# A graph network on one core: all of a second try's edits, and in the fine ranking a copy under the mask

**Profile.** The page is one execution under the profiler, slowest core; times in us unless marked ns, Lnnn a source line. Parts: engine busy times, 40 slices in busy tenths (PEclk is TensorE's granted clock), DMA queues, the critical chain, the costliest instruction groups (busy, mean ns, idle before and its releaser), DMA issues. The chain is left out here.

```text
span 27475.0 us, 550610 instructions
## 1 busy us (share of the span) xinstructions
PE 16950.8 (62%) x127548; PEld 14089.8 (51%) x127549; DVE 13569.5 (49%) x35418; ACT 10252.3 (37%) x24621; POOL 19970.1 (73%) x21441
## 2 busy tenths in 40 slices
PE   1010625887777776433333577777777777778777
PEld 0000304775223776333333577677677677677677
DVE  8202335887998555122222455455455455455455
ACT  0000003554333444333333344444444444444444
POOL 4777777775776776677777677777777777777776
PEclk6555655555999666555555799899899899899899
DMA  3113126888112443111211222222222222222222
GB/s 124 29 48 96 27 36 176 258 257 163 29 29 40 125 125 105 23 26 26 26 26 26 53 69 69 66 69 69 66 69 69 66 69 69 66 69 67 68 69 65
DMA packets 3124509, 2078.16 MB, mean 76 GB/s; under 512 B 2037027, under 2 KB 2626117, under 8 KB 3116263
## 3 DMA queue, kind: packets, MB, share of 16 engines
q1 hardware_dynamic: 2077064, 1025.08, 16.0%
q0 software_dynamic: 736448, 837.95, 12.7%
q10 hardware_dynamic: 309664, 203.36, 2.4%
HBM read 1645.31 MB, written 419.35 MB: 75 GB/s over the span
## 5 line engine op out<-in xcount | busy, mean ns | idle before, releaser
L2183 POOL DMA_INDIRECT e_got<-round_table,e_ring x9384 | 8970.4, 956 | 3137.2 <-issue 3002.4
L2434 DVE SCALAR_TENSOR_TENSOR e_spread<-e_ring,e_nodes,e_got 128x128 f32 x18816 | 5526.6, 353 | 5656.7 <-SPq L2149 3054.9
L2316 PE MATMUL e_outer_ps<-e_ring,e_spread 128*128 x37632 | 5697.1, 299 | 2837.8 <-DVE e_spread L2434 2770.6
L2316 PEld LDWEIGHTS e_outer_ps<-e_ring,e_spread 128*128 128x128 f32 x37632 | 5023.9, 208 | 3387.3 <-issue 3385.2
L2211 ACT ACTIVATE e_outer<-e_outer_ps 128x516 f32<-128x516 f32 x4704 | 2828.4, 601 | 6573.9 <-PE e_outer_ps L2316 6497.2
L1129 POOL DMA_INDIRECT g_got<-second_table,g_index x3232 | 3081.3, 953 | 931.6 <-issue 742.6
L1996 PE MATMUL g_sums<-g_load,g_hot 128*128 128x64 f32 x6464 | 1567.1, 424 | 2561.6 <-DVEq L2028 2539.7
L2327 PE MATMUL e_turn_ps<-ident,e_outer 128*128 128x128 f32 x18816 | 3043.0, 288 | 0.0
L1996 PEld LDWEIGHTS g_sums<-g_load,g_hot 128*128 128x128 f32 x6464 | 1438.9, 328 | 2689.8 <-issue 2667.4
L2222 ACT ACTIVATE e_turned<-e_turn_ps 128x512 f32<-128x512 f32 x4704 | 2785.4, 592 | 76.4 <-PE e_turn_ps L2327 67.1
L2327 PEld LDWEIGHTS e_turn_ps<-ident,e_outer 128*128 128x128 f32 x18816 | 2414.0, 151 | 0.4
(11 more groups left out here) (426 smaller groups left out, 23573.8 us busy)
## 6 DMA issues: line engine op xcount, KB each, us to landing
e_ring<-edges_by_node SPq DMA_DIRECT2D x2346, 272.0 KB
e_got<-round_table,e_ring POOLq DMA_INDIRECT x9384
edge_hidden<-h_hidden ACTq DMA_DIRECT2D x404, 256.0 KB, 4.0
a_inner<-edge_hidden SPq DMA_DIRECT2D x404, 256.0 KB
g_got<-second_table,g_index POOLq DMA_INDIRECT x3232, 2.3
edges_by_dst<-pad ACTq DMA_DIRECT2D x16, 2020.0 KB, 36.5
edges_by_src<-pad ACTq DMA_DIRECT2D x16, 2020.0 KB, 50.5
f_big<-edges_by_dst SPq DMA_DIRECT2D x16, 2020.0 KB
```

What stands on the lines that cost most here:

```text
L2183: g_.indirect_dma_start(got[:, u, :], None, k.round_table, bass.IndirectOffsetOnAxis(ap=index, axis=0)).then_inc(landed[q], 16)
L2316: last = t_.matmul(outer_ps[:, to:to + FULL], spread[n % 4][:, x, :], ring[:, bass.ds(at[x], 1), 0:FULL].rearrange("p a f -> p (a f)"), st ...
L2434: last = v.scalar_tensor_tensor(spread[n % 4][:, x, :].rearrange("p (j i) -> p j i", j=NEAR), ends.unsqueeze(2).to_broadcast(wide), nodes[ ...
```

**Timings so far.**

| what | value |
|---|---|
| runs, us | 27521.31, 27460.13, 27464.16 (median 27464.16) |
| the profiled execution, us | 27476.8, its span 27475.0, mean granted clock 0.743 |
| busy, of the span | PE 62%, DVE 49%, ACT 37%, POOL 73% |
| chain that ended last | POOL 24%, issue 14%, DMA 4%, the other engines 0% |
| DMA | 2078 MB moved, mean 76 GB/s |

**Task.**

```
h = relu(layernorm(x));  x = x + harmonic(h)        # layer 0
h = relu(layernorm(x));  x = x + attention(h)       # layer 1
h = relu(layernorm(x));  x = x + gating(h)          # layer 2
h = relu(layernorm(x));  x = x + edge_conv_gru(h)   # layer 3

harmonic:  Y = 16 real spherical harmonics of edge_attr_3
           agg[n] = sum over edges into n of h[src] x Y;  out = agg @ W + b
attention: 4 heads; score(src) + score(dst), leaky relu, softmax over the
           edges of one src, sum of h[dst] weighted, times w, mean of heads
gating:    h1 = fcnn_a(h), h2 = fcnn_b(h) (32 -> 128 -> 32); s = sigmoid(e)
           agg[n] = sum s * h2[other end] / (1e-7 + sum s), both directions
           out = h + relu(norm(h1 + agg))
edge conv: state = relu(h @ lin0 + b); w_e = 32 x 32 matrix of each edge's
           relu(e @ en1 + b) (128 words) @ en2
           6 times: m = relu(sum over edges into n of state[src] @ w_e + bias)
                    state = GRU(m, state)
```

**Patch.**

- Preparation and placing: the first networks' weights are loaded four times, `wa` and `lin` become block diagonals of four blocks; `select` is built on ACT, its memsets stand in the mask loop; the pads come after that on ACT's queue.
- Fine ranking: L802 and L803 give way to one copy under the mask.
- `project_nodes` (both uses): four blocks are transposed at once, without POOL's copy, and multiplied with the block diagonal; the loop is written out.
- `harmonic_layer`: ACT flattens a chunk before its one-hots; SP's last load of `key_words` goes to ACT's queue at the start of `attention_maxima`, where DVE waits for it at turn 7 instead of 5.
- Nine of the 101 turns of the edge scatter leave `attention_layer`: one at the end of `harmonic_layer`, one in `project_nodes("sc")`, one in `attention_tables`, one at the end of `attention_maxima`, three in `attention_output`, two in `node_networks`, each with its loads on SP's queue. In `attention_layer` SP's loop has bodies of 11 turns, ten of them with the scatter's loads.
- `attention_output`: two buffers of each array, groups overlapped, written out.
- `node_networks` computes the second network alone, in pieces of four blocks; the first goes into `gating_layer`, as 12 pieces on PE, ACT and DVE, one behind each eight turns of the first direction.
- `edge_conditioned_layer`: the state lies in `k.H`; `flat` holds all groups; transposes and copies of the state run at the start of a round, the relu of group 0 on ACT and those of groups 1 to 6 on POOL at its end.

The core of the diff:

```diff
# place_edges
+            act.wait_ge(blank, 2)
+            grid = [NB, NB, P]
+            a_.activation(select[0:NB, :, :], k.ident[0:NB, 0:NB].unsqueeze(2).to_broadcast(grid), ACT.Copy).then_inc(picked, 1)
+            a_.activation(select[HALF:HALF + NB, :, :], k.ident[HALF:HALF + NB, HALF:HALF + NB].unsqueeze(2).to_broadcast(grid),
+                          ACT.Copy, scale=float(P)).then_inc(picked, 1)
...
-            step(v.tensor_copy(select[0:NB, :, :], k.ident[0:NB, 0:NB].unsqueeze(2).to_broadcast(wide)))
-            step(v.tensor_scalar(select[HALF:HALF + NB, :, :], k.ident[HALF:HALF + NB, HALF:HALF + NB].unsqueeze(2).to_broadcast(wide),
-                                 float(P), None, ALU.mult))
-            step(v.memset(rank[:, :], 0.0))
+                if b == NB // 2:
+                    dve.wait_ge(cast, 1)
+                    v.memset(select[:, :, :], 0.0).then_inc(blank, 1)
+                    v.memset(pieces[:, :], 0.0).then_inc(blank, 1)
+                    step(v.memset(rank[:, :], 0.0))
             dve.wait_ge(counted, NB)
...
# refine_rank
-        step(v.tensor_tensor(along, along, mask[n % 2], ALU.mult))
-        step(v.tensor_tensor(place[:, :], place[:, :], along, ALU.add))
+        step(v.copy_predicated(place[:, :], mask[n % 2].bitcast(I32), along))
...
# project_nodes
+            def multiply(t):
+                pe.wait_ge(flattened, t + 1)
+                for u, (c, n) in enumerate(QUADS[t * BANK:(t + 1) * BANK]):
+                    at = t * 512 + u * NEAR * width
+                    last = nc.tensor.matmul(product[:, at:at + n * width], flat[0:n * D, c * P:(c + 1) * P],
+                                            rhs[0:n * D, 0:n, :].rearrange("p j w -> p (j w)"), start=True, stop=True)
+                last.then_inc(multiplied, 1)
+
+            for t in range(banks):
+                for c, n in QUADS[t * BANK:(t + 1) * BANK]:
+                    last = nc.tensor.transpose(turned_ps[0:n * D, c * P:(c + 1) * P],
+                                               src[:, c * NEAR:c * NEAR + n, :].rearrange("p j f -> p (j f)"), k.ident[:, :])
                 last.then_inc(turned, 1)
-                pe.wait_ge(flattened, g + 1)
-                pe.wait_ge(sunk, g + 1)
-                for j in range(G):
-                    last = nc.tensor.matmul(product[:, j * width:(j + 1) * width], flat[:, j * P:(j + 1) * P],
-                                            rhs, start=True, stop=True)
-                last.then_inc(multiplied, 1)
+                if t:
+                    multiply(t - 1)
+            multiply(banks - 1)
...
# harmonic_layer
+            for i in range(k.spare[0]):
+                for q in range(Q):
+                    sp.wait_ge(stored[q], 16 * (i + 2))
+                    load_inner(k, sp, i, q, first=i == 0)
             keys = k.edges[0].rearrange("(p t) w -> p t w", p=P)
             with nc.allow_non_contiguous_dma(reason="the first words of rows are read"):
-                for done, at in ((k.first_keys_in, slice(0, k.AHEAD)), (k.keys_in, slice(k.AHEAD, k.NT))):
...
+                    act.wait_ge(flipped, c + 1)
+                    nc.scalar.activation(turned[q % 2][0:D, :], turned_ps[:, :], ACT.Copy).then_inc(flat, 1)
                     act.wait_ge(free, c + 1)
                     one_hot_away(k, s, c, hot[q], near)
-                    act.wait_ge(flipped, c + 1)
-                    nc.scalar.activation(turned[q % 2][0:D, :], turned_ps[:, :], ACT.Copy).then_inc(flat, 1)
...
# new
+def load_inner(k, sp, i, q, first=False):
+    c = i * Q + q
+    if not first:
+        sp.wait_ge(k.scattered[q], i * (16 * U))
+    sp.dma_start(k.inner[q][:, :, 0:EH], k.hid_dram[:, bass.ds(c * (U * EH), U * EH)].rearrange("p (u f) -> p u f", u=U)
+                 ).then_inc(k.inner_in[q], 16)
+    sp.dma_start(k.inner[q][:, :, EH:EROW], k.tail_dram[:, bass.ds(c * (U * TAIL), U * TAIL)].rearrange("p (u f) -> p u f", u=U)
+                 ).then_inc(k.inner_in[q], 16)
+
+
+def scatter_inner(k, pool, i):
+
+    for q in range(Q):
+        pool.wait_ge(k.inner_in[q], i * 32 + 32)
+        pool.sem_inc(k.scattering, 1)
+        for u in range(U):
+            to = k.inner[q][:, u, E_TO:E_TO + 1].bitcast(I32)
+            k.nc.gpsimd.indirect_dma_start(k.fine_rows, bass.IndirectOffsetOnAxis(ap=to, axis=0),
+                                           k.inner[q][:, u, :], None).then_inc(k.scattered[q], 16)
+
+
+def spare_turns(k, place):
+
+    first = sum(k.spare[:place]) if place < 4 else k.TURNS - sum(k.spare[place:])
+    return range(first, first + k.spare[place])
...
# attention_maxima
+            keys = k.edges[s].rearrange("(p t) w -> p t w", p=P)
+            with nc.allow_non_contiguous_dma(reason="the first words of rows are read"):
+                act.dma_start(k.key_words[:, k.AHEAD:k.NT, :], keys[:, k.AHEAD:k.NT, 0:4]).then_inc(k.keys_in, 16)
...
# attention_layer
+            with sp.Fori(0, AWAY) as b:
+                for x in range(SPAN - 1):
+                    turn(b * SPAN + x, b * (SPAN - 1) + (x + EARLY))
+                turn(b * SPAN + (SPAN - 1))
+            for i in range(AWAY * SPAN, k.TURNS):
+                turn(i, i - AWAY + EARLY)
...
+            each_turn(pool, EARLY, k.TURNS - LATE, lambda i: scatter_inner(k, pool, i))
...
# node_networks, gating_layer
+def network_inner(k, ps, flat, n, unit):
+
+    j, blocks = unit
+    c = blocks[0] // NEAR
+    return k.nc.tensor.matmul(ps[:, 0:len(blocks) * P], k.w2in[j * D:(j + 1) * D, n, :],
+                              flat[j * D:(j + 1) * D, c * P:(c + len(blocks)) * P], start=True, stop=True, tile_position=(j * D, 0))
+
+
+def network_outer(k, ps, inner, n, unit):
+
+    for u in range(len(unit[1])):
+        last = k.nc.tensor.matmul(ps[:, u * D:(u + 1) * D], inner[:, u * P:(u + 1) * P], k.w2out[:, n, :], start=True, stop=True)
+    return last
...
+            def multiply(x, _):
+                network_inner(k, inner_ps, k.flat, 0, units[x]).then_inc(hidden, 1)
+                pe.wait_ge(inner_made, x + 1)
+                if x and [x] != pieces[-1][1:]:
+                    pe.wait_ge(taken, x)
+                network_outer(k, outer_ps[:, outer_at(x)], inner, 0, units[x]).then_inc(done, 1)
...
# edge_conditioned_layer
+                pool.wait_ge(added, (r + 1) * IG + 1)
+                pool.sem_inc(started, 1)
+                for g in range(1, k.NG):
+                    at = slice(g * G, (g + 1) * G)
+                    g_.tensor_scalar(flat_rows[:, at, :, :], by_block[:, at, :, :], k.conv_b[:, 0:1], 0.0, ALU.add, ALU.max).then_inc(r_rest, 1)
...
+                for g in range(k.NG):
+                    act.wait_ge(r_turned, r * k.NG + (g + 1))
+                    a_.activation(flat[D:W, g * G * P:(g + 1) * G * P], turned_ps[g % 2][0:D, :], ACT.Copy).then_inc(r_flat, 1)
...
-                flatten(0)
+                a_.activation(flat_rows[:, 0:G, :, :], by_block[:, 0:G, :, :], ACT.Relu, bias=k.conv_b[:, 0:1]).then_inc(r_first, 1)
                 for g in range(k.NG):
-                    if g + 1 < k.NG:
-                        if g >= 1:
-                            act.wait_ge(r_done, r * k.NG + g)
-                        flatten(g + 1)
...
# build
+            k.inner = [sb(f"a_inner{q}", [P, U, EROW]) for q in range(Q)]
+            k.spare = (1, 1, 1, 1, 3, 2)
```

441 lines of the change are left out of this document (252 added, 189 removed).

**Effect.** Run time went down by 1.7%.

The changed kernel takes 27013.21 us (median of 4 runs, 27006.75 to 27018.49) beside 27462.15 us for the kernel before (4 runs, 27458.30 to 27521.31): 0.9831 of the time, 95% interval 0.9814 to 0.9848. The profiled span is 27016.7 us instead of 27475.0, so 458.3 us are gone where the sum had 559. The result lies inside the range, 108 us above the predicted time.

A forecast was written before the change was run, and what follows sets the result against it. POOL's 20,590 indirect DMA issues at 1.2667 us were taken as the bound, leaving gaps and two slow stages to win. Terms -10 - 22 - 150 - 49 - 185 - 106 - 30 - 7 = -559 gave 26,905 us, range 26,810 to 27,070.

The forecast's parts named there:

- Harmonic layer, -150: Harmonic layer: flattening before the one-hots ends the ACT and PE ring, POOL becomes nearly the bound: 2214.8 to 2065 us, -150.
- rival (1): Harmonic layer stays slow because landings, at 0.94 DMA load, hold POOL's gathers: +60 to +150 us; chance 0.14.
- The copy, -22: Fine ranking: one masked copy instead of L802 and L803 stretches POOL's issues less, half of 47 us, less 2: -22.
- Rival (4): Fine ranking: masked copy stretches POOL as much as the pair, or the pair doesn't stall descriptor generation: +22 us; chance 0.10.
- From harmonic layer to maxima, -49: Gap before the maxima: four-block projection and earlier node-table store, with three scatter turns added, 142.5 to 93.5 us: -49.
- Attention layer and output, -291: Attention layer loses nine scatter turns and a landing wait, -185; attention output and node networks shorten by overlap and halving, -106.
- rival (2): Attention layer doesn't shorten because DVE's near_rows waits are the transfer's own, not the queue's: up to +185 us; chance 0.06.
- Second projection, -30: Projection ahead of the rounds: 7 x 5.87 us, mostly waiting for PE, become some 11: -30.
- rival (3): Maxima: the moved key words, 2816 KB in 16-byte pieces, slow them by +20 to +60 us; chance 0.08.
- Preparation, -10: Preparation and placing: scan some 14 us earlier, extra loads and copies give some 4 back: -10, bounds -14 and 0.
- Rounds, -7: Six rounds: group period stays 2.69 us, only the first group comes about 1.1 us earlier a round: -7, bounds -12 and +34.
- rival (5): Rounds: POOL's relu is slow, each us beyond 2.69 an instruction costs 36; at 18 us the gain is gone; chance 0.03.

**Why the prediction was right, and where its sizes were off.**

**Harmonic layer, -150: right in mechanism and size.** -152.7, and one edit alone gives -148. POOL became the bound at 2062.1 / 1616 = 1.276 us an issue, as worked out; rival (1), that landings hold it, is out.

**The copy, -22: right, a little small, and by another sum.** Alone it gives -28. The 47 us that the prediction gave to both L802 and L803 belong to the issues that start under L802 alone. In each kind a second issue starts under L803 and ends behind the mask L766; this is one (timeline before):

```profile
3613.96 1.84 DVE L803 TENSOR_TENSOR f_place<-f_place,f_big 128x1616 f32<-128x1616 f32 x1
3615.07 1.89 POOL L966 DMA_INDIRECT edges_by_src<-s_rows,s_to  x1 [0.30 <-issue]
```

Added up over the 33 kinds of the trace, what such issues take beyond 0.956 us is 47.4 us under L802 and 31.0 under L803; after, the issues under the copy have 46.9, and the second ones are gone. The copy thus holds POOL as long as L802 did, and the 47 were not halved: what went is the other 31. Rival (4) is out in both its forms.

**From harmonic layer to maxima, -49: -33.6.** The mechanism holds, but the gap takes 108.9 us where its terms made 93.5: 34.6 to the end of the first turn (27 in the sum), 30.1 to the end of the second (26), 39.7 for the tables, the store and the third (14 + 22.5). The turns lie beside other work less than was reckoned. Two of POOL's waits in the gap are these (POOL's timeline after; in the second row the turn's loads are late):

```profile
6442.64 1.01 POOL L1381 DMA_INDIRECT edges_by_node<-a_inner  x1 [10.48 <-issue]
...
6476.78 0.97 POOL L1381 DMA_INDIRECT edges_by_node<-a_inner  x1 [10.02 <-DMA a_inner<-edge_tails]
```

Another 19.7 us follow ahead of the third turn, whose loads stand behind the store of the node table. So the second and third turn cost in the gap what they save later; without them it takes 69.1 us.

**Attention layer and output, -291: -260.5.** POOL still sets the pace: the 1472 scatters in the layer take 1883.8 us, and 1868.0 with the relu on ACT, where 1865 was forecast; rival (2) is out. DVE's wait for `near_rows` fell from 413.1 to 213.5 us (waits after, in the layer: us in total, times, longest us). That fits the assumption that SP's queue was its cause, but no run took the queue apart.

```profile
DVE a_score L1779 <- DMA a_got<-near_rows: 213.5, 154, 2.7
```

Of the missing 30.5, 16.5 are the scatters' slower pace (back with the relu on ACT). Another 8 lie behind the layer, where the two blocks with their five turns take 131.4 us and not 123 (229.0 less 106): POOL waits 6.2, 8.1 and 11.8 us at the three block borders, and against the run without late turns the five bring 81.9 of 101.3. What is left, some 6, isn't traced.

**Second projection, -30: -35.4.** **The key words:** the maxima are 8.3 us longer, less than half of the 20 at which rival (3) begins; ACT was held 0.76 us by the issue. Still it is rival (3) in small, as far as the trace tells: the key words take 119.7 us to land (the last number, from the list of DMA issues after), and in the first 112 us the loss is complete, with the 81st gather 8.4 us later behind the first than in the trace before. No run moved this load alone.

```profile
key_words<-edges_by_src ACTq DMA_DIRECT2D x1, 2816.0 KB, 119.7
```

**Preparation, -10: -0.7.** The scan came 5.6 us earlier and not 10, since the memsets were not hidden in the mask loop. That gain was then spent where the prediction had named the danger and priced it at nothing: the pads lie beside the tile table's two transfers, 6.3 us by the run with the pads first.

**Rounds, -7: +17.** The sign of being wrong that the prediction named, a round border above 47 us, is there: 51 us. The step that failed is "the group period of 2.69 us stays". Two of its parts were mis-sized. POOL's relu is 3.264 us an instruction where about 1 was expected, past the 2.69 from which rival (5) counts; by its price that is (3.264 - 2.69) x 36 = 21 us. And the transposes that were moved to the start of a round had filled PE's time ahead of the gate products. In PE's timeline, first before, then after, the first 14 products take 1.83 us either way, but after the change 1.54 us of idle time stand ahead of them, and all further groups take 3.36.

```profile
17347.98 1.70 PE L2403 MATMUL e_outer_ps<-ident,e_state 128*32 128x128 f32 x14
17350.52 1.83 PE L2418 MATMUL e_turn_ps<-rgru,e_flat 65*128 65x128 f32 x14 [0.83 <-ACT e_flat L2271]
```
```profile
16873.03 1.83 PE L2582 MATMUL e_turn_ps<-rgru,e_flat 65*128 65x128 f32 x14 [1.54 <-ACT e_flat L2458]
16875.46 3.36 PE L2582 MATMUL e_sum_ps<-rgru,e_flat 65*128 65x128 f32 x14 [0.60 <-POOL e_flat L2366]
```

The windows of the state update, first before, then after, show the granted clock (before the last two numbers) at 0.93 and 0.57; after, it is 1.00 up to 16875 us, in the first group, and 0.50 behind that:

```profile
17348.50:17371.50 23.00, 17.11 (x144) 15.26 (x142) 12.48 (x34) 18.92 (x28) 0.00 (x0) 0.93 0.17 27
```
```profile
16872.00:16897.00 25.00, 21.43 (x98) 20.00 (x98) 11.32 (x31) 6.83 (x15) 19.53 (x6) 0.57 0.15 25
```

The two parts are worth about 2 and 3 us a round: without POOL's relu the gap falls from 51 to between 48.5 and 50.3 (49.1 in the mean), and with the clock kept up as well to 46.3. The price of rival (5) takes all 21 us for the relu, but with the relu gone PE's products still start 2.98 us apart, back to back at a clock of 0.50, so the two don't simply add. Even with both mended the gap is only 0.6 us below the 46.9 of before, about half of the 1.1.

**A term that the prediction didn't have: the scatters' pace.** Every scatter takes some 11 ns more, 17.3 us in the sort by dst, where nothing was changed, and 42 in all by the run with the relu on ACT. With the rounds (24 off), the late stages without the pace (14), the gap (15), the preparation (9), the maxima (8) and the gating layer (2) that is 114; less the 14 by which copy, harmonic layer and projection beat their terms, it makes up the 100 us. That the result still lies in the range is in part luck: its upper end left room for rivals (1), (3) and (4), and what used the room up was mostly something else.

**What to carry to other kernels.**

When one engine issues at a fixed pace, the gains are where it waits; a new order of two steps on another engine gave a third of the whole here, and a serial chain moved under that engine's issues gave most of the rest. Before work is moved off an engine, ask what it did for that engine: here PE's transposes, off the critical path, filled its idle time ahead of the gate products, and without them its clock fell. And an operation that the trace doesn't show should be measured on the engine that is to take it, not priced by the shape's time on another.

**What the runs showed of the hardware.**

POOL's tensor_scalar with an addition and a maximum takes 3.27 us for 32x896 fp32 elements, 3.65 ns for each element of a row, strided or not, where its copy of the same shape takes 0.92, or 1.03 ns. The Trainium skill ("GPSIMD Engine Reference", 4.1 Engine selection) says of elementwise work there, compared with VectorE: "1-input is roughly line-rate". The 3.27 us do not agree with that: VectorE's tensor_scalar over 128x1616 fp32 elements, with one operation, takes 1.00 us, or 0.62 ns.

In the first state update the granted clock was 0.51 to 0.57 in the three versions in which PE idled 1.54 us ahead of its first products: it was 1.00 when they started and 0.50 by the second group, and stayed there to the end of the windows, in one version with PE busy 25.70 of 26 us. It was 0.93 to 0.99 in the two versions in which transposes shortened this idle time to 0.83 us or to nothing. The idle time and the transposes were changed together, so which of them decides isn't told apart.

Open is the scatters' pace: a mean of 969 to 973 ns by dst in the changed kernel, in its versions with POOL's relu, and with one tensor_scalar over 32x8; 959 to 962 in the kernel before, in all versions with the relu on ACT, and in the runs with a copy or three larger operations on POOL. Both paces were met on one chip three times, and the versions with the relu on ACT carry all other edits, so neither the chip nor those edits are the cause. That the kind of instruction isn't, and that one small tensor_scalar is enough, rests on a single execution each. Whether it hangs on how POOL's program lies in memory was not tried.
